# First attention block: who makes chunk 7's products and who sums which key tiles

## The chip, the cores and the metric

The program runs on the eight cores of one Trainium2 chip, each with four of the 32 images, and no core talks to another. Each core has TensorE (matmul), VectorE, ScalarE, GpSimd and SyncE, which issues the DMAs; each works through its own queue in order and waits on semaphores. The metric is the device time in microseconds (us) of the slowest core; lower is better.

## The reference

A depthwise 3x3 convolution whose centre tap is replaced by the input itself, and on its result a self-attention over all positions of an image, with a learned scale and a residual.

```python
def _L0_conv_ref(x, kernel):                      # x: 32 x 56 x 56 x 64
    k = kernel * mask                             # the centre tap is 0
    out = conv_general_dilated(x, k_hwio, padding='SAME', feature_group_count=ch)
    return out + x

def _L1_conv_ref(x, kernel_f, kernel_g, kernel_h, gamma):
    xf = x.reshape(B, N, C)                       # N = 56 * 56 = 3136
    f = einsum('bnc,cd->bnd', xf, kernel_f)       # 64 -> 8
    g = einsum('bnc,cd->bnd', xf, kernel_g)       # 64 -> 8
    h = einsum('bnc,cd->bnd', xf, kernel_h)       # 64 -> 64
    s = einsum('bnd,bmd->bnm', g, f)
    beta = softmax(s, axis=-1)
    o = einsum('bnm,bmc->bnc', beta, h)
    return gamma * o + x
```

## The kernel before

A core holds its four images as two pairs; the 64 channels of both images of a pair fill the 128 partitions. Positions are cut into seven chunks of 448 (`BP`) per pair. The same cut serves the queries: there are 14 blocks (`ALL`), block a being 448 queries of both images of a pair, and in each block the 3136 keys go by in 24 tiles of 128 and a last one of 64 (`FULL` = 24, `UNITS` = 25). A unit (a, m) is one key tile m of one block a.

What a unit does: TensorE makes the scores of the tile into `s_ps` (`scores`, L622 in block 0, L615 later), ScalarE takes their exponential into one of ten tiles of `p` (`exponential`, L826), TensorE multiplies it with the values `h` into `turn_ps` (`weighted`, L665 and L658), and the softmax's denominator is collected by adding the tiles of `p` elementwise: this sum is shared by VectorE (L1141) and GpSimd (`acc_pool`, L1284), joined at tile 22 (`add_pool_sum`, L1112), and ends in `total`. `total` is folded (L1074), spread over partitions by DMAs and inverted. An exponential waits until the tile whose place it takes has been summed.

Block 0 is different, since features and values of the first pair are still being made beside it. For each chunk c: the convolution makes `y`; TensorE makes the features f, g and the values h from `y` into a bank of `acc_ps` (`features`, L536); ScalarE copies the values (`keep_values`, L900); VectorE splits f and g into bf16 parts in `stack` (`split`, six groups of rows, L1013 to L1040); TensorE turns the stack over into `turn_ps` (`turn_features`, L377); ScalarE copies the result into `fg` (`keep_features`, L884), and only then can the tiles of chunk c be scored. Beside units 17 to 19 the second query block is prepared: a sample of scores (L573), its maximum and the shift made from it on VectorE (`shift`, L1047 and L1050), the turn of the queries on TensorE and their copy on VectorE (`keep_queries`, L1056).

The convolution is shared: chunks 1 and 2 on TensorE, 0 and 3 on VectorE, 4, 5, 6 and, in block 0 too, chunk 7 (the first of the second pair) on GpSimd. GpSimd's form is a product of `x` with one tap into `tap_out` and an add into `y` (L1269), eight per chunk. ScalarE makes the products of the first `PRODUCTS` = 24 (chunks 4 to 6, `product`, L858), up to two behind an exponential; the rest GpSimd makes itself (L1264).

The order around the change is written by hand. `EARLY_SUMS` says how many units VectorE has gone through before it splits chunk c + 1. Before the change all tiles of block 0 are summed by VectorE: even ones in `acc_even`, odd ones in `acc_odd` (both SBUF, L1098 and L1101) up to tile 17, then the two are merged (L1092), and tiles 18 to 23 go into the PSUM banks `acc_ps` (L1104), which are free by then; last comes the fold of the left keys (L1068) and the add of the two parts into `total` (L1085). Block 1's preparation (`features` of chunk 7, L536) waits for `total`, as it writes into `acc_ps`. The class `Sums` counts at which value of a semaphore each tile is summed.

## Time and profile before

| | us |
|---|---|
| median of 3 runs | 442.52 |
| lowest and highest | 442.51, 443.33 |
| profiled execution, whole | 443.41 |
| its longest span, core 0 | 441.0 |
| shortest span, core 7 | 437.4 |

| core 0 | busy us | share of the span |
|---|---|---|
| TensorE (PE) | 405.8 | 92% |
| ScalarE (ACT) | 382.6 | 87% |
| VectorE (DVE) | 377.6 | 86% |
| GpSimd (POOL) | 349.0 | 79% |

The span is the time from the first to the last instruction of a core; the whole execution is 2.4 us longer. All four engines are busy for most of the span, so a mean over it says little: what a change in block 0 is worth is read from the waits in that block. The granted TensorE clock is a share of 2.4 GHz; 0.50 is its lower level, 1.2 GHz. In a row with "xN" the second number is the time from the start of the first to the end of the last of N instructions, and what stands in brackets is the idle time ahead of the row and what ended it.

### The profile page before, as it was taken

How to read it: one execution, taken by the hardware profiler on the slowest of the kernel's cores; microseconds unless marked ns; L12 is line 12 of the kernel's file. 1: busy time of each engine (PE TensorE's matmuls, PEld its weight loads, DVE VectorE, ACT ScalarE, POOL GpSimd, SP SyncE). 2: the span in 40 equal slices, each digit the busy share in tenths (PEclk: the TensorE clock that was granted, in tenths of full speed). 3: DMA queues.
4: the chain of work that ended last, by engine and by line, in shares of the span. 5: the costliest groups of instructions: out<-in, count | busy, mean ns of one | idle time of the engine just before them, and what ended most of it. 6: DMA issues, size and time to landing. Idle time of an engine off the chain costs nothing.

```text
span 441.0 us, 11189 instructions; the slowest of 8 cores (437.4 to 441.0 us)
## 1 busy us (share of the span) xinstructions
PE 405.8 (92%) x4295; PEld 174.1 (39%) x4295; DVE 377.6 (86%) x487; ACT 382.6 (87%) x517; POOL 349.0 (79%) x242
## 2 busy tenths in 40 slices
PE   9698799699999999999999999999999999999991
PEld 4344343334434334343343444443444434343440
DVE  5746898887999999999999997999989898999783
ACT  4877377399899998999989999999999999999983
POOL 3988996079799998999989969686867858595872
PEclk9979899799999999999999999999999999999997
DMA  7400000002103011021210211110010111110101
GB/s 186 146 2 1 0 1 1 3 2 54 28 3 73 5 44 38 5 53 25 44 35 4 53 39 43 27 33 24 5 54 6 33 26 33 26 33 26 17 18 38
DMA packets 35418, 14.22 MB, mean 32 GB/s; under 512 B 30624, under 2 KB 35104, under 8 KB 35232
## 3 DMA queue, kind: packets, MB, share of 16 engines
q1 hardware_dynamic: 35360, 13.46, 13.0%
q8 instruction: 35, 0.57, 0.6%
q14 instruction: 23, 0.19, 0.2%
HBM read 6.92 MB, written 3.54 MB: 24 GB/s over the span
## 4 chain that ended last, share of the span: by engine, by line
PE 50%; DVE 22%; ACT 15%; issue 10%; DMA 1%; SPq 1%; DVEq 0%; ACTq 0%
PE turn_ps L658 30%; DVE acc_ps L1141 10%; ACT p L826 9%; PE s_ps L615 8%; PE acc_ps L536 3%; PE turn_ps L665 2%; PE acc_ps L517 2%; DVE acc_ps L1112 2%; DVE total L1141 2%; DMA x<-in_x 1%; DVE stack L1013 1%; ACT o L839 1%; ACT acc_odd L848 1%; DVE acc_ps L1104 1%; PE turn_ps L646 1%
## 5 line engine op out<-in xcount | busy, mean ns | idle before, releaser
L826 ACT ACTIVATE p<-s_ps 128x896 f32<-128x896 f32 x336 | 297.6, 939 | 12.7 <-PE s_ps L622 5.9
L658 PE MATMUL turn_ps<-p,h 64*64 64x448 f32 x2496 | 290.6, 539 | 1.8 <-ACT o L839 1.8
L1141 DVE TENSOR_TENSOR acc_ps<-acc_ps,p 128x896 f32<-128x896 f32 x174 | 191.4, 1100 | 27.5 <-ACT p L826 13.4
L1284 POOL TENSOR_TENSOR acc_pool<-acc_pool,p 128x896 f32<-128x896 f32 x73 | 154.7, 2119 | 16.1 <-ACT p L826 13.8
L615 PE MATMUL s_ps<-fg 51*64 51x448 bf16 x1248 | 122.4, 355 | 2.0 <-ACT p L826 1.4
L658 PEld LDWEIGHTS turn_ps<-p,h 64*64 64x64 f32 x2496 | 92.9, 134 | 65.8 <-issue 42.7
L1269 POOL TENSOR_TENSOR y<-y,tap_out 128x448 f32<-128x448 f32 x70 | 90.1, 1287 | 4.4 <-POOL y L1269 0.5
L615 PEld LDWEIGHTS s_ps<-fg 51*64 51x64 bf16 x1248 | 36.2, 104 | 108.4 <-ACT p L826 93.2
L1284 POOL TENSOR_TENSOR acc_pool<-p 128x896 f32<-128x896 f32 x13 | 27.6, 2123 | 51.3 <-ACT p L826 51.3
L1141 DVE TENSOR_TENSOR acc_ps<-p 128x896 f32<-128x896 f32 x13 | 30.4, 2335 | 2.2 <-DVE stack L1050 1.8
L536 PE MATMUL acc_ps<-w,y 128*128 128x160 f32 (+1 forms) x112 | 18.6, 313 | 8.4 <-DVE total L1141 4.8
L867 ACT ACTIVATE tap_out<-x,taps 128x448 f32<-128x448 f32 x36 | 26.0, 723 | 0.0
L1074 DVE TRANSPOSE_TENSOR_REDUCE den_part<-total 128x28 f32<-128x896 f32 x13 | 23.7, 1820 | 0.0
L665 PE MATMUL turn_ps<-p,h 128*64 128x448 f32 x96 | 23.5, 579 | 0.0
L536 PEld LDWEIGHTS acc_ps<-w,y 128*128 128x128 f32 x112 | 17.3, 206 | 13.2 <-DVE total L1141 8.2
L1013 DVE CAST stack<-acc_ps 128x192 bf16<-128x192 f32 (+1 forms) x56 | 15.3, 315 | 7.5 <-ACT h L900 7.1
L839 ACT ACTIVATE o<-turn_ps,gamma 128x896 f32<-128x896 f32 x13 | 13.1, 1007 | 8.6 <-PE turn_ps L646 8.6
L1264 POOL TENSOR_SCALAR tap_out<-x,taps 128x448 f32<-128x448 f32 x20 | 18.9, 944 | 0.0
L858 ACT ACTIVATE tap_out<-x,taps 128x448 f32<-128x448 f32 x24 | 14.5, 661 | 3.2 <-DMA x<-in_x 3.2
L1269 POOL TENSOR_TENSOR y<-x,tap_out 128x448 f32<-128x448 f32 x10 | 11.7, 1170 | 6.9 <-ACT tap_out L858 6.1
L1291 POOL TENSOR_TENSOR scaled<-o 128x448 f32<-128x448 f32 x13 | 15.1, 1165 | 1.4 <-ACT o L839 1.4
L1306 POOL TENSOR_TENSOR out_block<-scaled,y 128x448 f32<-128x448 f32 x13 | 14.8, 1139 | 1.7
(110 smaller groups left out, 304.7 us busy)
## 6 DMA issues: line engine op xcount, KB each, us to landing
rden<-rden_hop SPq DMA_DIRECT2D x26, 112.0 KB, 3.0
out<-out_block SPq DMA_DIRECT2D x13, 224.0 KB, 2.3
x<-in_x SPq DMA_DIRECT2D x1, 1682.0 KB, 11.7
x<-in_x SPq DMA_DIRECT2D x6, 232.0 KB, 6.2
fg<-stack SPq DMA_TRANSPOSE x52, 2.4
den_terms<-left_hop SPq DMA_DIRECT2D x26, 3.5 KB, 2.1
x<-in_x SPq DMA_DIRECT2D x1, 290.0 KB, 3.3
out<-out_block SPq DMA_DIRECT2D x2, 112.0 KB, 1.7
```

Source lines behind the costliest of these rows:

```text
L536: mm = pe.matmul(made[:, t * FGH:t * FGH + cols], mem.y[:, col:col + KT], mem.w[:, 0:cols], start=True, stop=True)
L615: mm = pe.matmul(mem.s_ps[KH * k:KH * k + KH, u % 2, i, 0:BP], mem.fg[rows, 0, col + KH * k:col + KH * k + KH], g[rows, :], start=True, st ...
L658: mm = pe.matmul(mem.turn_ps[ch, k, 0:BP], mem.h[keys, q, m, ch], mem.p[keys, (a * FULL + m) % SLOTS, i, :], start=(m == 0), stop=(k != i ...
L665: mm = pe.matmul(mem.o_of(a)[ch, 0:BP], mem.h[:, q, m, ch], mem.p[:, (a * FULL + m) % SLOTS, i, :], start=(m == 0), stop=False)
L826: act.activation(mem.p[:, n % SLOTS, :, :], mem.s_ps[:, u % 2, :, 0:BP], ACT.Exp)\
L867: act.activation(grid(mem.tap_out[:, n % TAP_SLOTS, :]), tap_view(mem, B, r, c), ACT.Copy, scale=mem.taps[:, 3 * r + c:3 * r + c + 1]).the ...
L1013: dve.tensor_copy(to, fg[:, :, :, k, :].unsqueeze(3).to_broadcast([128, NT, 2, to.shape[3], FEAT]))\
L1074: dve.tensor_reduce(mem.den_part[:, 0:2 * BP // SQUARE], squares(mem.total.rearrange("p i n -> p (i n)")), AX_X, ALU.add, apply_transpose= ...
L1141: dve.tensor_tensor(to, before, tile, ALU.add).then_inc(s["dve_sums"], 1)
L1264: pool.tensor_scalar(tap, tap_view(mem, B, r, c), mem.taps[:, 3 * r + c:3 * r + c + 1], 0.0, ALU.mult, ALU.add).then_inc(s["products"], 1)
L1269: pool.tensor_tensor(y, y if k else tap_view(mem, B, 1, 1), tap, ALU.add).then_inc(s["conv_pool"], 1)
L1284: pool.tensor_tensor(mem.acc_pool[:, :, :], before, tile, ALU.add).then_inc(s["pool_sums"], 1)
```

## The change

Five things change in block 0, none elsewhere.

- `PRODUCTS` is 32: ScalarE also makes the eight products of chunk 7; `products(2)` stands behind every exponential of these units already and now has work in four more places.
- `pool_units(0)` is [15, 17, 19, 21]: GpSimd sums these four tiles into `acc_pool`, behind chunk 7's eight adds and ahead of chunk 8's first taps.
- A new function `add_even`: GpSimd then adds the merged `acc_even` into `acc_pool`.
- VectorE no longer adds `acc_even` into `total` at the end. It adds GpSimd's sum into `acc_ps` behind tile 22 (`add_pool_sum`), and the add of tile 23 writes `total`. The fold of the left keys comes behind it.
- `EARLY_SUMS` is [0, 4, 5, 7, 10, 14, 0]: the splits of chunks 3, 4, 5 and 6 come after fewer units. With tiles 15 and 17 gone, the alternation of `acc_even` and `acc_odd` goes by a count of its own (`Sums`).

```diff
--- before.py
+++ after.py
@@ -76,10 +76,10 @@
 DVE_CONV = [0, 3]
 POOL_CONV = [4, 5, 6] + list(range(BLOCKS, ALL))
 TAP_SLOTS = 8
-PRODUCTS = 24
+PRODUCTS = 32
 WARMING, WARMING_COLS = 5, 336
 UNITS_AHEAD = 2
-EARLY_SUMS = [0, 4, 7, 9, 12, 16, 0]
+EARLY_SUMS = [0, 4, 5, 7, 10, 14, 0]
 FIRST_IN_BANKS = 18
 EXTRA_AT = 14
 EARLY_EXTRA = {1: 1, 8: 3, 12: 5, 16: 6}
@@ -123,7 +123,7 @@
 def pool_units(a):
 
     if a == 0:
-        return []
+        return [15, 17, 19, 21]
     if a < BLOCKS:
         return [1, 4, 7, 10, 13, 16, 19]
     return [1, 3, 6, 8, 11, 13, 15, 17, 19] if a == BLOCKS else [1, 3, 6, 8, 11, 13, 16, 19]
@@ -171,29 +171,31 @@
 
 
     def __init__(self):
-        self.begin, self.dve, self.pool, self.joined, self.total = {}, {}, {}, {}, {}
+        self.begin, self.dve, self.pool, self.joined, self.total, self.pooled = {}, {}, {}, {}, {}, {}
         d = p = 0
         for a in range(ALL):
             self.begin[a] = d
-            for k, m in enumerate(dve_units(a)):
-                if a == 0:
-                    self.dve[a, m] = m // 2 + 1 if m < 4 else max(m, FIRST_IN_BANKS + 1) - 1 if m >= FIRST_IN_BANKS else m - 1
-                else:
+            if a == 0:
+                early = [m for m in dve_units(a) if m < FIRST_IN_BANKS]
+                late = [m for m in dve_units(a) if m >= FIRST_IN_BANKS]
+                for k, m in enumerate(early):
+                    self.dve[a, m] = k // 2 + 1 if k < 4 else k - 1
+                self.merged = self.dve[a, early[-1]] + 1
+                for k, m in enumerate(late):
+                    self.dve[a, m] = self.merged + max(k, 1) + (m > join_at(a))
+            else:
+                for k, m in enumerate(dve_units(a)):
                     self.dve[a, m] = d + max(k, 1) + (m > join_at(a))
             d = self.dve[a, FULL - 1]
-            if a == 0:
-                d += 1
-                self.dve[a, FULL] = d
-                d += 1
-                self.joined[a] = self.total[a] = d
-            else:
-                self.joined[a] = self.dve[a, join_at(a)] + 1
-                self.total[a] = d
-                d += a < LAST
-                self.dve[a, FULL] = d
+            self.joined[a] = self.dve[a, join_at(a)] + 1
+            self.total[a] = d
+            d += a < LAST
+            self.dve[a, FULL] = d
             for k, m in enumerate(pool_units(a)):
                 p += k > 0
                 self.pool[a, m] = p if k else p + 1
+            p += a == 0
+            self.pooled[a] = p
 
     def of(self, a, m):
         return ("pool_sums", self.pool[a, m]) if (a, m) in self.pool else ("dve_sums", self.dve[a, m])
@@ -1081,33 +1083,35 @@
                 late = mem.acc_ps[:, :, 0:BP]
                 if m == FULL:
                     fold_left(0)
-                    dve.wait_ge(s["dve_sums"], SUMS.joined[0] - 1)
-                    dve.tensor_tensor(mem.total[:, :, :], late, acc[0], ALU.add).then_inc(s["dve_sums"], 1)
                     fold_total(0)
                     return
-                if m in (0, 2):
-                    return
                 if m == FIRST_IN_BANKS:
-                    dve.wait_ge(s["dve_sums"], m - 2)
+                    dve.wait_ge(s["dve_sums"], SUMS.merged - 1)
                     dve.tensor_tensor(acc[0], acc[0], acc[1], ALU.add).then_inc(s["dve_sums"], 1)
+                mine = [n for n in dve_units(0) if (n < FIRST_IN_BANKS) == (m < FIRST_IN_BANKS)]
+                if m not in mine or m == mine[0] or m == 2:
                     return
                 tile = mem.p[:, m % SLOTS, :, :]
-                before = mem.p[:, (m - 1) % SLOTS, :, :]
                 dve.wait_ge(s["exp_done"], m + 1)
                 if m in (1, 3):
+                    before = mem.p[:, m - 1, :, :]
                     dve.tensor_tensor(acc[m // 2], before, tile, ALU.add).then_inc(s["dve_sums"], 1)
                 elif m < FIRST_IN_BANKS:
+                    own = acc[(SUMS.dve[0, m] - 1) % 2]
                     dve.wait_ge(s["dve_sums"], SUMS.dve[0, m] - 2)
-                    dve.tensor_tensor(acc[m % 2], acc[m % 2], tile, ALU.add).then_inc(s["dve_sums"], 1)
+                    dve.tensor_tensor(own, own, tile, ALU.add).then_inc(s["dve_sums"], 1)
                 else:
+                    before = mem.p[:, mine[0] % SLOTS, :, :] if m == mine[1] else late
                     dve.wait_ge(s["dve_sums"], SUMS.dve[0, m] - 1)
-                    dve.tensor_tensor(late, before if m == FIRST_IN_BANKS + 1 else late, tile, ALU.add)\
+                    dve.tensor_tensor(mem.total[:, :, :] if m == FULL - 1 else late, before, tile, ALU.add)\
                         .then_inc(s["dve_sums"], 1)
+                if m == join_at(0):
+                    add_pool_sum(0)
 
             def add_pool_sum(a):
 
                 acc = mem.acc_ps[:, :, 0:BP]
-                dve.wait_ge(s["pool_sums"], SUMS.pool[a, pool_units(a)[-1]])
+                dve.wait_ge(s["pool_sums"], SUMS.pooled[a])
                 dve.wait_ge(s["dve_sums"], SUMS.joined[a] - 1)
                 dve.tensor_tensor(acc, acc, mem.acc_pool[:, :, :], ALU.add).then_inc(s["dve_sums"], 1)
 
@@ -1283,6 +1287,13 @@
                     pool.wait_ge(s["pool_sums"], SUMS.pool[a, m] - 1)
                 pool.tensor_tensor(mem.acc_pool[:, :, :], before, tile, ALU.add).then_inc(s["pool_sums"], 1)
 
+            def add_even():
+
+                pool.wait_ge(s["dve_sums"], SUMS.merged)
+                pool.wait_ge(s["pool_sums"], SUMS.pooled[0] - 1)
+                pool.tensor_tensor(mem.acc_pool[:, :, :], mem.acc_pool[:, :, :], mem.acc_even[:, :, :], ALU.add)\
+                    .then_inc(s["pool_sums"], 1)
+
             def sum_halves(a):
 
                 o = mem.o[:, a % 2, :, :]
@@ -1327,6 +1338,9 @@
                 for B in POOL_CONV[:EARLY_CHUNKS]:
                     for k in range(len(TAPS)):
                         convolve_tap(B, k)
+            for m in pool_units(0):
+                add_up(0, m)
+            add_even()
             for a in range(1, ALL):
                 B = prepared_in(a + 1)
                 for what, n in pool_plan(a):
```

VectorE's order between the split of chunk 2 and that of chunk 4; a split is the rows from the first CAST to the second add with `stack`. Before:

```order
L1040 TENSOR_TENSOR stack<-acc_ps,stack 128x8x8 x2
L1101 TENSOR_TENSOR acc_even<-acc_even,p 128x896
L1101 TENSOR_TENSOR acc_odd<-acc_odd,p 128x896
L1101 TENSOR_TENSOR acc_even<-acc_even,p 128x896
L1013 CAST stack<-acc_ps 128x8x24
L1013 CAST stack<-acc_ps 128x8x3x8
L1031 TENSOR_TENSOR acc_ps<-acc_ps,stack 128x4x2x8 x2
L1013 CAST stack<-acc_ps 128x8x16
L1013 CAST stack<-acc_ps 128x8x2x8
L1040 TENSOR_TENSOR stack<-acc_ps,stack 128x8x8 x2
```

After the change:

```order
L1042 TENSOR_TENSOR stack<-acc_ps,stack 128x8x8 x2
L1102 TENSOR_TENSOR acc_even<-acc_even,p 128x896
L1015 CAST stack<-acc_ps 128x8x24
L1015 CAST stack<-acc_ps 128x8x3x8
L1033 TENSOR_TENSOR acc_ps<-acc_ps,stack 128x4x2x8 x2
L1015 CAST stack<-acc_ps 128x8x16
L1015 CAST stack<-acc_ps 128x8x2x8
L1042 TENSOR_TENSOR stack<-acc_ps,stack 128x8x8 x2
L1102 TENSOR_TENSOR acc_odd<-acc_odd,p 128x896
L1102 TENSOR_TENSOR acc_even<-acc_even,p 128x896
```

The sums of tiles 5 and 6 stood ahead of chunk 3's split and stand behind it.

VectorE's order at the end of block 0, from tile 16's sum; `smax` is the sampled maximum, `fg` the copy of the queries, `den_part` the folds. Before:

```order
L1101 TENSOR_TENSOR acc_even<-acc_even,p 128x896
L1047 TENSOR_REDUCE smax<-turn_ps 128x8
L1050 TENSOR_SCALAR stack<-smax 128x8
L1101 TENSOR_TENSOR acc_odd<-acc_odd,p 128x896
L1092 TENSOR_TENSOR acc_even<-acc_even,acc_odd 128x896
L1056 COPY fg<-turn_ps 128x448
L1104 TENSOR_TENSOR acc_ps<-p 128x2x448
L1104 TENSOR_TENSOR acc_ps<-acc_ps,p 128x2x448 x4
L1068 TENSOR_REDUCE den_part<-p_left 128x14
L1085 TENSOR_TENSOR total<-acc_ps,acc_even 128x896
L1074 TENSOR_REDUCE den_part<-total 128x28
```

After the change:

```order
L1102 TENSOR_TENSOR acc_odd<-acc_odd,p 128x896
L1049 TENSOR_REDUCE smax<-turn_ps 128x8
L1052 TENSOR_SCALAR stack<-smax 128x8
L1090 TENSOR_TENSOR acc_even<-acc_even,acc_odd 128x896
L1058 COPY fg<-turn_ps 128x448
L1106 TENSOR_TENSOR acc_ps<-p 128x2x448
L1106 TENSOR_TENSOR acc_ps<-acc_ps,p 128x2x448
L1116 TENSOR_TENSOR acc_ps<-acc_ps,acc_pool 128x2x448
L1106 TENSOR_TENSOR total<-acc_ps,p 128x896
L1070 TENSOR_REDUCE den_part<-p_left 128x14
L1076 TENSOR_REDUCE den_part<-total 128x28
```

Tile 17's sum ahead of the merge is gone, three of five sums into `acc_ps` are gone, the join with `acc_pool` stands ahead of the last tile, and `total` is that tile's sum.

ScalarE's order from the copy of chunk 1's `y`; `tap_out` is a product for GpSimd, `p` an exponential, `h` values, `fg` turned features. Before:

```order
L900 COPY h<-acc_ps 128x384
L858 ACTIVATE tap_out<-x,taps 128x448 x2
L826 ACTIVATE p<-s_ps 128x896 x2
L884 COPY fg<-turn_ps 128x2x448
L900 COPY h<-acc_ps 128x384
L826 ACTIVATE p<-s_ps 128x896
L884 COPY fg<-turn_ps 128x2x448
L826 ACTIVATE p<-s_ps 128x896
L906 COPY h<-s_ps 128x128
L900 COPY h<-acc_ps 128x384
```

After the change:

```order
L828 ACTIVATE p<-s_ps 128x896
L860 ACTIVATE tap_out<-x,taps 128x448 x2
L828 ACTIVATE p<-s_ps 128x896
L886 COPY fg<-turn_ps 128x2x448
L902 COPY h<-acc_ps 128x384
L860 ACTIVATE tap_out<-x,taps 128x448 x2
L828 ACTIVATE p<-s_ps 128x896
L886 COPY fg<-turn_ps 128x2x448
L860 ACTIVATE tap_out<-x,taps 128x448 x2
L828 ACTIVATE p<-s_ps 128x896
L908 COPY h<-s_ps 128x128
L902 COPY h<-acc_ps 128x384
L860 ACTIVATE tap_out<-x,taps 128x448 x2
```

Four pairs of products are new, each behind an exponential (tiles 5, 6, 7 and 8).

## Rows read from the trace of the kernel before

**Rows 1.** Spans of the cores and mean granted TensorE clock.
```profile
core 0: 441.0 us, clock 0.973
...
core 6: 439.8 us, clock 0.976
```

**Rows 2.** Instructions of PE, 39 to 69 us: start, us, engine, line, what.
```profile
39.98 0.61 PE L377 MATMUL turn_ps<-ident_b,stack 128*128 128x128 bf16 x8 [1.50 <-DVE stack L1040]
...
47.59 0.87 PE L377 MATMUL turn_ps<-ident_b,stack 128*128 128x128 bf16 x8 [3.01 <-DVE stack L1040]
...
55.17 1.18 PE L536 MATMUL acc_ps<-w,y 128*128 128x160 f32 x8
...
67.75 0.61 PE L377 MATMUL turn_ps<-ident_b,stack 128*128 128x128 bf16 x8 [0.18 <-DVE stack L1040]
```

**Rows 3.** Instructions of DVE, 39 to 48 us.
```profile
39.75 1.97 DVE L1101 TENSOR_TENSOR acc_even<-acc_even,p 128x896 f32<-128x896 f32 x1
...
43.58 2.02 DVE L1101 TENSOR_TENSOR acc_even<-acc_even,p 128x896 f32<-128x896 f32 x1
45.52 0.61 DVE L1013 CAST stack<-acc_ps 128x192 bf16<-128x192 f32 x2
...
47.09 0.36 DVE L1040 TENSOR_TENSOR stack<-acc_ps,stack 128x64 bf16<-128x64 f32 x2
```

**Rows 4.** Instructions of ACT, 37 to 50 us.
```profile
37.69 1.23 ACT L858 ACTIVATE tap_out<-x,taps 128x448 f32<-128x448 f32 x2
...
41.64 0.48 ACT L900 COPY h<-acc_ps 128x384 f32<-128x384 f32 x1
...
48.49 0.91 ACT L884 COPY fg<-turn_ps 128x896 bf16<-128x896 bf16 x1 [4.74 <-PE turn_ps L377]
```

**Rows 5.** Instructions of POOL, 39 to 94 us.
```profile
39.64 6.95 POOL L1269 TENSOR_TENSOR y<-y,tap_out 128x448 f32<-128x448 f32 x4 [0.49 <-POOL y L1269]
...
71.88 1.14 POOL L1269 TENSOR_TENSOR y<-y,tap_out 128x448 f32<-128x448 f32 x1
91.06 2.10 POOL L1284 TENSOR_TENSOR acc_pool<-p 128x896 f32<-128x896 f32 x1 [18.04 <-ACT p L826]
```

**Rows 6.** Instructions of DVE, 72 to 86 us.
```profile
72.19 0.88 DVE L1050 TENSOR_SCALAR stack<-smax 128x8 bf16<-128x8 f32 x1
...
76.58 4.71 DVE L1104 TENSOR_TENSOR acc_ps<-acc_ps,p 128x896 f32<-128x896 f32 x4
...
82.16 1.09 DVE L1085 TENSOR_TENSOR total<-acc_ps,acc_even 128x896 f32<-128x896 f32 x1
83.29 1.81 DVE L1074 TRANSPOSE_TENSOR_REDUCE den_part<-total 128x28 f32<-128x896 f32 x1
```

**Rows 7.** Instructions of ACT, 69 to 73 us: the exponentials of tiles 18 to 21.
```profile
69.66 3.35 ACT L826 ACTIVATE p<-s_ps 128x896 f32<-128x896 f32 x4
```

**Rows 8.** Instructions of PE, 79 to 86 us.
```profile
83.31 2.24 PE L536 MATMUL acc_ps<-w,y 128*128 128x160 f32 x8 [3.60 <-DVE total L1085]
```

**Rows 9.** Instructions of POOL and DVE in block 2, 118 to 122 us.
```profile
118.14 2.10 POOL L1284 TENSOR_TENSOR acc_pool<-p 128x896 f32<-128x896 f32 x1 [2.09 <-ACT p L826]
120.19 2.00 POOL L1269 TENSOR_TENSOR y<-y,tap_out 128x448 f32<-128x448 f32 x1
...
118.39 2.80 DVE L1141 TENSOR_TENSOR acc_ps<-p 128x896 f32<-128x896 f32 x1 [0.20 <-DVE stack L1050]
```

**Rows 10.** Busy time by stretch: from:to, length, each engine, clock, DMA.
```profile
47.60:52.00 4.40, 4.40 (x22) 2.65 (x22) 3.43 (x3) 2.31 (x4) 4.32 (x4) 0.63 0.00 0
...
83.30:85.00 1.70, 1.69 (x6) 1.69 (x7) 1.70 (x1) 0.00 (x0) 0.00 (x0) 0.50 0.00 0
```

**Rows 11.** `total` of blocks 0 and 1 on DVE, core 0, then core 6 twice.
```profile
111.80 1.09 DVE L1141 TENSOR_TENSOR total<-acc_ps,p 128x896 f32<-128x896 f32 x1
...
82.19 1.09 DVE L1085 TENSOR_TENSOR total<-acc_ps,acc_even 128x896 f32<-128x896 f32 x1
...
110.52 1.09 DVE L1141 TENSOR_TENSOR total<-acc_ps,p 128x896 f32<-128x896 f32 x1
```

## The prediction

> **What bounds the kernel now.** I read the spans of the eight cores first, then TensorE's queue over the first block, then the three engines that feed it, and last the stretches with the granted clock. The reader is to see that only the first 113 us are open to this change. On core 0 block 1's `total` is complete at 111.80 + 1.09 = 112.89 us and the span is 441.0, so 328.1 us follow; on core 6 it is 110.52 + 1.09 = 111.61 and 439.8, so 328.2 [rows 1, 11]. Two cores that differ by 1.3 us there differ by the same at the end. Whatever the change wins before block 1's `total` therefore reaches the end whole, and nothing else of the program moves.
>
> In those first 113 us TensorE stands still twice for VectorE on core 0, the slowest core. At 44.58 it has nothing to do until chunk 3's stack is split, and resumes at 47.59 after 3.01 us [rows 2]. VectorE was late since three sums stood ahead of the split, the first at 39.75 and the third at 43.58, each near 2.0 us, and the split ran only from 45.52 to 47.45 [rows 3]. From 79.71 it waits 3.60 us for `total`, which VectorE ends at 83.25 after a chain of five sums, the fold of the left keys and the add of `total` [rows 6, 8]. After each of the two stalls the granted clock is at its lower level, 1.2 GHz: 0.63 as a mean over 47.6 to 52, 0.50 over 83.3 to 85 [rows 10].
>
> **How the two engines hold each other.** This decides the sizes. In block 2 VectorE's sum of two SBUF tiles starts at 118.39, right behind a GpSimd sum of 118.14, and takes 2.80 instead of the 1.09 of row 111.80 [rows 11]; the GpSimd add behind it, at 120.19, takes 2.00 instead of its usual 1.14 [rows 9]. Read as turns: GpSimd holds until 120.24, VectorE then works for 0.95, GpSimd then for 1.1. The first block agrees: four GpSimd adds beside three sums take 6.95, so 1.74 each [rows 5], and the sums 1.97 and 2.02 [rows 3]. Even the small write of the shift at 72.19 takes 0.88 and ends with the GpSimd add that runs from 71.88 to 73.02 [rows 5, 6]. A sum with one operand in PSUM pays nothing: four in 4.71 [rows 6].
> The Trainium skill, SBUF — State Buffer, section Who interferes with whom, says that VectorE with two SBUF inputs, or a copy-like operation in a two-port mode, and GpSimd take a shared port in turns for a whole instruction each. By that rule, the trace agrees (2.80 instead of 1.09), the end of the first block below comes at 80.9; with ports that never collide it would come at 77.5.
>
> **The change part by part.**
> *VectorE, earlier splits.* Tiles 5 and 6 leave the place ahead of chunk 3's split, so one sum stands there and not three. The split then waits for ScalarE's copy of chunk 3's values.
> *ScalarE, eight more products.* They go in pairs behind the exponentials of tiles 5, 6, 7 and 8. A pair costs 1.14 us from start to start (37.69 to the next exponential at 38.83) [rows 4], four pairs 4.56. ScalarE had 4.74 idle ahead of the copy at 48.49 [rows 4], and that idle hides most of them; without it they would all count. The first pair moves the copy of chunk 3's values, which ended at 41.64 + 0.48 = 42.1 [rows 4], to 42.86. So split 3 runs 42.9 to 44.84 (1.94 long, as from 45.52 to 47.45) [rows 3], and TensorE turns chunk 3 at 44.87 instead of 47.59: 2.7 us sooner, with no stall of 3 us, so at the full clock.
> From there step by step: turn and features (0.6 and 1.18, overlapping [rows 2]) end 46.5. ScalarE: copy 46.3, pair 47.4, exponential 48.3, two copies 48.9, pair 50.0, exponential of tile 9 at 50.9. TensorE now waits 1.1 for that one, a new small stall. Split 4 waits for the values and runs 48.98 to 50.9; turn 4 at 51.3.
> *GpSimd, no products of its own.* Chunk 7 is eight adds of 1.1. Beside VectorE's sums 5 to 9 each pair of add and sum takes about 2.05, and the eight end at 59.2. But each sum now meets an add: 7, 8, 9 run 50.9 to 56.9 and split 5 ends 58.8; turn 5 at 58.9. Then GpSimd is idle and sums 10 to 13 take 1.0 each; split 6 runs 63.2 to 65.15 and turn 6 starts at 65.2 instead of 67.75 [rows 2]. Mid-block gain: 2.55. The exponentials of tiles 18 to 21, one each 0.81 us [rows 7], start behind the copy of chunk 6 at 67.05 instead of 69.66: 19 ends 68.8, 21 ends 70.4.
> *The end of the block.* VectorE loses five steps (15, 17, 19, 21 and the separate add into `total`) and gains one (the join). It now waits for GpSimd, which makes four sums of 2.1 each (2.12 over the row of block 2, from 118.14 on, and over 91.06) [rows 5, 9]. The first, 15 with 17, fits in 64.4 to 66.5. Then, by turns:
> GpSimd +19: 68.85 to 70.95. The shift's write comes at 69.4 and is held until 71.05. GpSimd +21: to 73.15; the merge of even and odd is held behind it, 73.2 to 74.15. GpSimd adds the merged sum: 74.25 to 76.35. VectorE's 18 with 20, two SBUF inputs, comes at 74.5 and is held to 76.35, ends 77.3. Then +22 at 77.4, the join at 78.6, `total` at 79.8, each 1.2 apart, done 80.9. That is 10.5 us behind tile 21's exponential, against 83.25 - 73.0 = 10.2 before: the end of the block gains nothing by itself, although VectorE has four steps fewer. The tail is not VectorE's work any more but five turns of a shared port. What is queued behind the join is `total`, the folds and split 7, and TensorE waits for them.
> TensorE ends its last product at about 78.1 (turn of the queries held to 71.1 by the shift, the first scores of block 1 to 74.5 by the queries) and waits 2.8 instead of 3.6.
> *Clock.* A stall of 1.50 at 38.5 was followed by full-speed turns [rows 2], stalls of 3.01 and 3.60 by the low level [rows 8, 10]. 2.8 is nearest to 3.01, so I take the lower level again after it, and leave block 1 as long as before: 29.65 from `total` to `total` on core 0 (83.25 to 112.89 [rows 6, 11]). The other end is core 6, where the clock fell later and stayed low for a shorter time: 83.28 to 111.61, 28.33 [rows 11]; so the bound is 1.3 more.
> *Fold of the left keys.* It (0.9 us, between 81.29 and 82.16 [rows 6]) moves behind `total`, ahead of the fold of 1.81 [rows 6]. Split 7 at the low clock waits for features and values (2.24 [rows 8] plus 0.48, both behind `total`), which covers the two folds (2.7): nothing. At full clock it would cost about 1.0 of what that clock gives back.
>
> **Sum.** `total` of block 0 at 80.9 instead of 83.25: 2.35 less, of which 2.55 to 2.7 are the mid-block split and about -0.3 the end. The profiled execution took 443.41 us, 2.4 more than its longest span. 443.41 - 2.35 = 441.06. The median of the runs shown, 442.52, is 0.89 below that execution, so the same sum against the median is 440.2. All times below are against the median. A measurement of this kernel can tell 0.2%, 0.9 us, from no change.
>
> **Rivals.**
> *The turns fall kindly.* If the shift's write is not held (it comes while GpSimd is idle), the merge goes at 70.95, GpSimd's third sum at 71.9, the fourth 74.9 to 77.0, `total` at 79.3. Gain 4.0: 438.5, and with 1.3 from the clock 437.2. For it: 0.5 us of shift in exp 19 or in the sample is enough. Against: tile 19's exponential and the sample are 0.1 us apart and both hang on the same turn 6. If no operation were held at all, GpSimd's last three sums would run back to back from 68.85 to 75.2, the join end at 76.4 and `total` at 77.5: a gain of 5.75, 436.8. The 2.80 of rows 9 speaks against it.
> *ScalarE becomes the bound in the middle.* The products' 4.56 are almost its whole idle time there, 4.74 [rows 4]. If each copy for VectorE comes a pair later still (h of chunks 3 and 4 are both behind one), the mid-block gain is gone: `total` at 80.9 + 2.5 = 83.4, and 442.5, no change. Against: in my steps TensorE waits 1.1 for it once, no more.
> *Slower: GpSimd's chain is the bound.* Between tile 21's exponential and `total` 10.2 + 2.55 = 12.75 us are free before the kernel loses. My steps take 10.5. A further hold there costs 2.1 of GpSimd and 0.95 of VectorE. With one the gain is 2.35 - 3.05 = -0.7, still within the 0.9; with two it is slower by 3.75: 446.3. The chain decides from the second on. For it: four VectorE operations are issued while GpSimd works. Against: I have counted all three holds that the order allows, and a fourth needs exponentials later than the rows give.
>
> **How the numbers follow.** My forecast, 440.2, has 0.46, with its own range of 439.1 to 441.5. Kinder turns, with either clock, 0.26 (437.2 to 439); no holds at all 0.06; ScalarE as the bound and no change 0.14; the GpSimd chain, slower, 0.08. The range from 436.8 to 442.5 leaves out most of the last case and the best of the others, some 2 in 10 with what I have not thought of. Faster than 441.6 I hold for 0.77: the first three cases; within 0.2% for 0.15; slower for 0.08.
>
> **What would show it.** No stall of 3 us ahead of turn 3, and the full clock from 45 to 60. Split 3 at 42.9, turn 6 at about 65.2. Sums 7 to 9 near 2.0 each, 10 to 13 near 1.0. GpSimd's four sums after 64 us, with the shift's write, the merge and 18 with 20 each longer than alone. `total` of block 0 near 80.9 on the core that was slowest, block 1's `total` 28.3 to 29.7 later, 328.1 us to the end. I am wrong if the end of the block takes far less or more than 10.5 us from tile 21's exponential, if the clock stays full after `total`, or if another core, which now has the least favourable clock in the first 30 us, ends at another place than core 0 did.

## The result and the profile after

| | before | after |
|---|---|---|
| device time, median | 442.52 us | 438.39 us |
| lowest and highest | 442.05, 443.33 | 437.09, 460.04 |
| ratio, 95% interval | | 0.9899 (0.9884 to 0.9913) |
| profiled execution | 443.41 us | 438.14 us |
| longest and shortest span | 441.0, 437.4 | 436.4, 433.8 |

The kernel is 1.0% faster: 4.1 us, where 2.3 were forecast. The whole range, 436.8 to 442.5, held it; the forecast's own range, 439.1 to 441.5, did not. In some executions a pair or a die of cores works at a lower clock all through (the 460.04 is one): the ratios leave such executions out, the spans below leave such cores out (on the chip of the first four experiments they are those of cores 4 to 7, as cores 0 to 3, which its ratios hold, were a little slow in all its executions), and a dash in the table of experiments stands where the kernel before had no execution without them.

The slowest core is now core 7. Its turn of chunk 2 stands at 40.70 us, at 39.98 on core 0 before [rows 2], so 0.72 lies ahead of the change. Lines after the change are numbered 2 to 4 higher (`total` L1106, in later blocks L1145; GpSimd's sums L1288, its last add L1294).

TensorE's instructions on core 7 (start, us, engine, line, what, idle ahead of it), to be set beside [rows 2, 8]:

```profile
40.70 0.61 PE L379 MATMUL turn_ps<-ident_b,stack 128*128 128x128 bf16 x8 [1.50 <-DVE stack L1042]
45.73 0.87 PE L379 MATMUL turn_ps<-ident_b,stack 128*128 128x128 bf16 x8 [0.35 <-DVE stack L1042]
52.08 0.36 PE L624 MATMUL s_ps<-fg 51*128 51x448 bf16 x2 [1.03 <-ACT p L828]
52.38 0.62 PE L379 MATMUL turn_ps<-ident_b,stack 128*128 128x128 bf16 x8
59.32 0.88 PE L379 MATMUL turn_ps<-ident_b,stack 128*128 128x128 bf16 x8
65.32 0.61 PE L379 MATMUL turn_ps<-ident_b,stack 128*128 128x128 bf16 x8
...
79.38 1.22 PE L538 MATMUL acc_ps<-w,y 128*128 128x160 f32 x8 [1.93 <-DVE total L1106]
```

The stall of 3.01 ahead of chunk 3's turn is 0.35. The 3.60 ahead of the features of chunk 7 is 1.93 here, and 1.1 on core 5 (below). Cores 1 to 6 have a stall that cores 0 and 7 lack: 2.2 us ahead of the turn of chunk 6, and behind it the granted clock fell on all six (mean 0.60 to 0.71 over the 2.5 us behind it). Core 4:

```profile
63.35 0.61 PE L379 MATMUL turn_ps<-ident_b,stack 128*128 128x128 bf16 x8 [2.20 <-DVE stack L1042]
```

The end of block 0 on VectorE, core 7, beside [rows 6]:

```profile
69.75 1.42 DVE L1052 TENSOR_SCALAR stack<-smax 128x8 bf16<-128x8 f32 x1
71.07 1.08 DVE L1090 TENSOR_TENSOR acc_even<-acc_even,acc_odd 128x896 f32<-128x896 f32 x1
72.07 0.38 DVE L1058 COPY fg<-turn_ps 128x448 bf16<-128x448 bf16 x1
72.37 2.68 DVE L1106 TENSOR_TENSOR acc_ps<-p 128x896 f32<-128x896 f32 x1
...
77.03 1.10 DVE L1116 TENSOR_TENSOR acc_ps<-acc_ps,acc_pool 128x896 f32<-128x896 f32 x1 [0.77 <-POOL acc_pool L1294]
78.23 1.09 DVE L1106 TENSOR_TENSOR total<-acc_ps,p 128x896 f32<-128x896 f32 x1
...
84.38 0.19 DVE L1052 TENSOR_SCALAR stack<-acc_ps 128x8 bf16<-128x8 f32 x1
```

And on GpSimd and ScalarE of the same core, beside [rows 5, 7]:

```profile
65.06 2.08 POOL L1288 TENSOR_TENSOR acc_pool<-p 128x896 f32<-128x896 f32 x1 [5.69 <-ACT p L828]
69.04 5.06 POOL L1288 TENSOR_TENSOR acc_pool<-acc_pool,p 128x896 f32<-128x896 f32 x2 [1.90 <-ACT p L828]
71.27 2.83 POOL L1288 TENSOR_TENSOR acc_pool<-acc_pool,p 128x896 f32<-128x896 f32 x1
74.24 2.76 POOL L1294 TENSOR_TENSOR acc_pool<-acc_pool,acc_even 128x896 f32<-128x896 f32 x1
...
67.22 3.35 ACT L828 ACTIVATE p<-s_ps 128x896 f32<-128x896 f32 x4
```

(The third row is the second of the two sums in the row above it, by itself.) The reader is to see who starts first. VectorE's write of the shift, eight columns that take 0.19 in block 1 (84.38), takes 1.42: it is held until GpSimd's sum of tile 19 is done at about 71.1. The next instruction in VectorE's queue, the merge, starts at 71.07 and takes its usual 1.08. GpSimd's sum of tile 21 starts at 71.27, 0.20 behind the merge, and is held: 2.83. Its exponential had ended at 70.57, but the program also makes it wait for the sum of tile 19. `total` is complete at 79.32, so 8.75 us behind that exponential.

On core 5 the merge goes first as well, for another reason:

```profile
69.41 0.25 DVE L1052 TENSOR_SCALAR stack<-smax 128x8 bf16<-128x8 f32 x1
69.56 1.08 DVE L1090 TENSOR_TENSOR acc_even<-acc_even,acc_odd 128x896 f32<-128x896 f32 x1
...
67.54 2.08 POOL L1288 TENSOR_TENSOR acc_pool<-acc_pool,p 128x896 f32<-128x896 f32 x1 [3.78 <-ACT p L828]
70.16 2.43 POOL L1288 TENSOR_TENSOR acc_pool<-acc_pool,p 128x896 f32<-128x896 f32 x1 [0.54 <-ACT p L828]
...
68.36 1.73 ACT L828 ACTIVATE p<-s_ps 128x896 f32<-128x896 f32 x2 [0.90 <-PE s_ps L624]
```

The write is hardly held (0.25), and tile 21's exponential ends at 70.09, when the merge has begun. Cores 0 and 7 end the block like core 7, cores 1 to 6 like core 5; when the kernel was run again it was six like core 7 and two like core 5. From turn 6 to the end of `total` both take 14.0 to 14.1.

For a balance over the program I cut each core's profiled execution at four events. Means over the eight cores, in us:

| | turn 2 to turn 6 | turn 6 to end of `total` 0 | to end of `total` 1 | rest |
|---|---|---|---|---|
| before | 28.59 | 15.55 | 29.05 | 328.19 |
| after | 26.51 | 14.03 | 28.02 | 328.87 |
| difference | -2.08 | -1.52 | -1.03 | +0.68 |

The sum is -3.95; turn 2 was another 0.84 sooner in that execution, which I do not count: it lies ahead of the change, and between the cores of one execution it differs by 4.4.

### The profile page after: what moved, and what is told of

Same layout as the page of the kernel before. It is cut to its first block, busy times and chain, and to the rows that moved or that the text cites. A ratio compares the mean times of both kernels' runs of the same rounds, so it can differ in the third digit from the quotient of the medians.

```text
span 436.4 us, 11189 instructions; the slowest of 8 cores (433.8 to 436.4 us)
## 1 busy us (share of the span) xinstructions
PE 403.6 (92%) x4295; PEld 172.0 (39%) x4295; DVE 374.6 (86%) x483; ACT 386.7 (89%) x525; POOL 347.2 (80%) x238
## 4 chain that ended last, share of the span: by engine, by line
PE 47%; DVE 19%; ACT 19%; issue 9%; POOL 2%; DMA 2%; SPq 1%; DVEq 0%; ACTq 0%; POOLq 0%
PE turn_ps L660 28%; DVE acc_ps L1145 11%; ACT p L828 11%; PE s_ps L617 8%; PE acc_ps L538 2%; ACT tap_out L860 2%; PE turn_ps L667 2%; DVE acc_ps L1116 2%; PE acc_ps L519 2%; DMA x<-in_x 2%; DVE total L1145 2%; ACT o L841 1%; ACT acc_odd L850 1%; PE turn_ps L648 1%; ACT tap_out L869 1%
## 5 line engine op out<-in xcount | busy, mean ns | idle before, releaser
L1145 DVE TENSOR_TENSOR acc_ps<-acc_ps,p 128x896 f32<-128x896 f32 x174 | 191.4, 1100 | 26.9 <-ACT p L828 12.8
L1288 POOL TENSOR_TENSOR acc_pool<-acc_pool,p 128x896 f32<-128x896 f32 x75 | 159.6, 2128 | 18.3 <-ACT p L828 15.8
L1288 POOL TENSOR_TENSOR acc_pool<-p 128x896 f32<-128x896 f32 x14 | 29.6, 2118 | 44.4 <-ACT p L828 44.4
L1145 DVE TENSOR_TENSOR acc_ps<-p 128x896 f32<-128x896 f32 x13 | 30.8, 2369 | 1.9 <-DVE stack L1052 1.4
L869 ACT ACTIVATE tap_out<-x,taps 128x448 f32<-128x448 f32 x36 | 26.0, 723 | 0.0
L1015 DVE CAST stack<-acc_ps 128x192 bf16<-128x192 f32 (+1 forms) x56 | 15.4, 317 | 10.1 <-ACT h L902 9.6
L1076 DVE TRANSPOSE_TENSOR_REDUCE den_part<-total 128x28 f32<-128x896 f32 x13 | 23.6, 1812 | 0.0
L538 PE MATMUL acc_ps<-w,y 128*128 128x160 f32 (+1 forms) x112 | 16.9, 294 | 7.0 <-DVE total L1145 5.1
L860 ACT ACTIVATE tap_out<-x,taps 128x448 f32<-128x448 f32 x32 | 19.5, 666 | 4.1 <-DMA x<-in_x 4.1
L538 PEld LDWEIGHTS acc_ps<-w,y 128*128 128x128 f32 x112 | 15.7, 190 | 11.8 <-DVE total L1145 8.5
L1116 DVE TENSOR_TENSOR acc_ps<-acc_ps,acc_pool 128x896 f32<-128x896 f32 x14 | 15.4, 1100 | 2.1 <-POOL acc_pool L1294 0.8
```

The source lines that it names most:

```text
L538: mm = pe.matmul(made[:, t * FGH:t * FGH + cols], mem.y[:, col:col + KT], mem.w[:, 0:cols], start=True, stop=True)
L860: act.activation(grid(mem.tap_out[:, n % TAP_SLOTS, :]), tap_view(mem, B, r, c), ACT.Copy, scale=mem.taps[:, 3 * r + c:3 * r + c + 1]).the ...
L869: act.activation(grid(mem.tap_out[:, n % TAP_SLOTS, :]), tap_view(mem, B, r, c), ACT.Copy, scale=mem.taps[:, 3 * r + c:3 * r + c + 1]).the ...
L1076: dve.tensor_reduce(mem.den_part[:, 0:2 * BP // SQUARE], squares(mem.total.rearrange("p i n -> p (i n)")), AX_X, ALU.add, apply_transpose= ...
L1116: dve.tensor_tensor(acc, acc, mem.acc_pool[:, :, :], ALU.add).then_inc(s["dve_sums"], 1)
L1145: dve.tensor_tensor(to, before, tile, ALU.add).then_inc(s["dve_sums"], 1)
```

## The experiments

Theory A at the start: three separate parts, the middle of block 0 (splits), its end (GpSimd's sums) and block 1's clock; ScalarE's products are hidden. The rivals are in the expectations. Each execution's time is that of its slowest core, which varies by some 2 us with the place where the clock falls, so beside the ratio I give the median span of the cores over all runs (24 to 116 spans) minus that of the kernel before on the same chip, and for the profiled execution the stretches of the table above (means of eight cores, of four in "splits only, again"). The first four kernels below, up to products and sums, ran on one chip; changed again, splits with sums, queries first, and merge in the banks (VectorE alone) on a second; splits only again and the other three on a third. The stretches of before are those of the first profile throughout.

| kernel | ratio (95%) | median span against before | turn 2 to 6 | turn 6 to `total` 0 | `total` 0 to 1 |
|---|---|---|---|---|---|
| before | 1 | 0 | 28.59 | 15.55 | 29.05 |
| changed (first; again) | 0.9899; 0.9900 (0.9885 to 0.9915) | -5.1 (again) | 26.51; 25.65 | 14.03; 14.01 | 28.02; 28.24 |
| products only | 0.9987 (0.9967 to 1.0007) | -0.6 | 29.84 | 14.94 | 28.73 |
| splits only (first; again) | 0.9886 (0.9849 to 0.9923) | -5.15; -4.75 | 23.59; 23.51 | 16.43; 16.34 | 29.42; 29.14 |
| products, splits | 0.9904 (0.9866 to 0.9942) | -3.8 | 26.40 | 15.31 | 28.67 |
| products, sums | 0.9936 (0.9914 to 0.9958) | -2.3 | 28.52 | 14.02 | 28.21 |
| splits, sums | 0.9973 (0.9963 to 0.9983) | -1.2 | 23.64 | 19.93 | 28.81 |
| queries first | 0.9951 (0.9938 to 0.9965) | -2.35 | 25.86 | 15.77 | 28.81 |
| merge in banks, VectorE alone | 0.9891 (0.9871 to 0.9911) | -6.7 | 23.46 | 15.02 | 28.87 |
| busy in the stall | - | -2.4 | 28.76 | 15.69 | 26.88 |
| merge in banks, changed kernel | - | -5.3 | 26.21 | 13.15 | 27.99 |
| merge in banks, VectorE, busy | - | -6.7 | 23.53 | 14.93 | 28.02 |

### Parts alone

**Splits only.** The kernel before with one line changed:

```diff
-EARLY_SUMS = [0, 4, 7, 9, 12, 16, 0]
+EARLY_SUMS = [0, 4, 5, 7, 10, 14, 0]
```

> The kernel before with the new places of the splits alone: VectorE splits chunks 3 to 6 sooner, GpSimd still makes chunk 7's products, VectorE still makes all sums. Theory A (the middle and the end of block 0 are two separate gains): the stall of 3 us ahead of turn 3 goes, turn 6 starts 2 to 2.6 us sooner, the end of the block stays as long as before (about 10.2 us from tile 21's exponential to total), so 440.0 to 441.0 against 442.5. Rival B (the end of the block alone sets the time, GpSimd's chain of products for chunk 7 or VectorE's sums catch up what the middle wins): total of block 0 moves by under 0.5 us and the time stays at 442.3 to 442.7.

Measured: 0.9886, span -5.15. The rival (no change) falls, but so does theory A's size: this one line is worth all that the whole change is worth, as far as kernels on two chips can be compared (-5.1 and -5.15; 0.9899 and 0.9886). Core 5 of its profile:

```profile
37.99 0.61 PE L377 MATMUL turn_ps<-ident_b,stack 128*128 128x128 bf16 x8 [1.50 <-DVE stack L1040]
42.52 0.88 PE L377 MATMUL turn_ps<-ident_b,stack 128*128 128x128 bf16 x8
...
61.57 0.61 PE L377 MATMUL turn_ps<-ident_b,stack 128*128 128x128 bf16 x8 [0.64 <-DVE stack L1040]
...
77.97 2.24 PE L536 MATMUL acc_ps<-w,y 128*128 128x160 f32 x8 [4.44 <-DVE total L1085]
```

Two products of GpSimd's own on that core, the second held by VectorE's sums, and one of these sums:

```profile
60.56 0.64 POOL L1264 TENSOR_SCALAR tap_out<-x,taps 128x448 f32<-128x448 f32 x1
...
62.39 2.40 POOL L1264 TENSOR_SCALAR tap_out<-x,taps 128x448 f32<-128x448 f32 x1
...
63.28 1.08 DVE L1101 TENSOR_TENSOR acc_odd<-acc_odd,p 128x896 f32<-128x896 f32 x1
```

Turn 6 stands 23.6 behind turn 2, in the changed kernel 24.6 (core 7) to 27.0 (core 5). The 0.35 ahead of turn 3 and the 1.03 for the exponential are not there: they belong to the products. At the end it waits 4.44 for `total`, the most of all kernels that leave GpSimd out of the sums.

> The kernel before with the new places of the splits alone, once more, now beside the three below. Theory B (what the products cost the middle is about what GpSimd's sums give the end): ratio 0.987 to 0.991, the same as the changed kernel's 0.990 within 0.2%. Rival (the 0.9886 of the first comparison was the chip's): 0.993 or more.

The span is 4.75 under that of before, on the third chip: theory B holds, the splits alone equal the changed kernel to within what the spans can tell.

**Products only.**

```diff
-PRODUCTS = 24
+PRODUCTS = 32
```

> The kernel before with chunk 7's eight products on ScalarE alone; splits and sums stay. Theory A: the stall ahead of turn 3 stays about 3 us (three sums still stand ahead of the split), GpSimd's adds are done sooner but nobody waits for them, ScalarE's 4.56 us of products lie in its idle time: 442.2 to 443.2. Rival B (ScalarE's products delay its copies for VectorE by more than its idle time hides): 443.5 to 445. Rival C (a freed GpSimd shortens VectorE's sums enough to move the splits): 440 to 441.

0.9987: no change that can be told; 441.9 in the terms of 442.5, just under theory A's 442.2. The middle got 1.25 longer and the end 0.6 shorter, since VectorE's last sums meet no GpSimd work.

**Products and splits**, the changed kernel without GpSimd's sums:

> The changed kernel without GpSimd's sums: products and splits are new, VectorE makes all sums of block 0. Theory A (middle gain stands alone): the middle of the changed kernel, so turn 6 within 0.5 us of it, but the end of the block about 10.2 us behind tile 21's exponential and not 8.75: 439.5 to 440.5, some 1.5 over the changed kernel. Rival B (the sums on GpSimd bring nothing, since their chain is as long as VectorE's was): within 0.5 us of the changed kernel's 438.4.

By the stretches theory A holds: the middle is that of the changed kernel (26.40 and 26.51), the end 1.3 longer. By the time it does not: 0.9904 is 438.3 in the terms of 442.5, -3.8 is 438.7, both inside rival B's 438.4 plus or minus 0.5 and under theory A's 439.5. The 1.3 between -3.8 and the changed kernel's -5.1 is between two chips, and the ratios don't show it. Against splits only on the same chip, adding the products makes the kernel 1.35 slower by these spans, 0.6 by those of cores 0 to 3; the ratios can't tell the two apart. In the profiles the middle is 2.8 longer, the end 1.1 shorter.

**Products and sums**, with the old splits:

> The changed kernel with the old places of the splits: products and GpSimd's sums are new. Theory A: the stall of about 3 us ahead of turn 3 stays, the end of the block is shorter by about 1.5 us (8.75 us from tile 21's exponential to total): 440.5 to 441.5. Rival B (the splits carry no gain of their own): 438.2 to 439.

-2.3, so 440.2 in the terms of 442.5, a little under theory A's 440.5 to 441.5. By the ratio it is 439.7 (438.7 to 440.7), between theory A and rival B. The stretches are theory A's: the stall ahead of turn 3 is 2.86 as a mean, the end of the block as short as in the changed kernel (14.02).

**The changed kernel again, and splits with sums** (products back on GpSimd, `PRODUCTS = 24`):

> The changed kernel itself, unchanged, beside the kernel before and the three below on one chip, so that it can be set against the splits alone (ratio 0.9886 in their own comparison). Theory A (the three parts add up: splits, products, sums): clearly faster than the splits alone, ratio 0.984 to 0.987. Theory B, formed after the first four runs (ScalarE's products take back from the middle what GpSimd's sums give at the end): ratio 0.988 to 0.991, no better than the splits alone.

> The changed kernel with chunk 7's products back on GpSimd: splits and GpSimd's four sums are new. With the splits alone GpSimd is busy with chunk 7 until about 70 us, so its four sums and the add of the merged sum (five of 2.1 to 2.7 us) can't begin before. Theory B: the middle is as with the splits alone (turn 6 near 61.6), but total of block 0 comes only at 81 to 84 us: 442 to 447 in the terms of a kernel before of 442.5, ratio 1.00 to 1.01. The products are then what has to be moved to make the sums possible, and cost what the sums bring. Rival: the sums hide behind VectorE's, and the time is that of the splits alone (0.988) or better.

0.9900 and 0.9973. Theory B holds in both; the second time is a little under what was expected (`total` 0 comes at 80.8 to 81.7 us, inside the expected 81 to 84 or just ahead of it). The middle is that of splits only, and then VectorE and TensorE wait for GpSimd. Its core 5, POOL, DVE and PE:

```profile
69.78 2.09 POOL L1288 TENSOR_TENSOR acc_pool<-p 128x896 f32<-128x896 f32 x1
72.02 4.28 POOL L1288 TENSOR_TENSOR acc_pool<-acc_pool,p 128x896 f32<-128x896 f32 x2
76.44 2.07 POOL L1294 TENSOR_TENSOR acc_pool<-acc_pool,acc_even 128x896 f32<-128x896 f32 x1
...
78.54 1.10 DVE L1116 TENSOR_TENSOR acc_ps<-acc_ps,acc_pool 128x896 f32<-128x896 f32 x1 [9.23 <-POOL acc_pool L1294]
...
80.89 2.23 PE L538 MATMUL acc_ps<-w,y 128*128 128x160 f32 x8 [8.75 <-DVE total L1106]
```

So the three parts are not a sum. Sums on GpSimd cost 3.8 without the products (from about -5 to -1.2) and bring up to 1.3 with them; the products cost 0.6 to 1.35 without the sums. Together the two are worth about nothing over the splits.

### Which engine goes next

**Queries first.** In the changed kernel, one call moved ahead of the merge:

```diff
                 if m == FIRST_IN_BANKS:
+                    if query_in(0) is not None:
+                        keep_queries(query_in(0))
                     dve.wait_ge(s["dve_sums"], SUMS.merged - 1)
                     dve.tensor_tensor(acc[0], acc[0], acc[1], ALU.add).then_inc(s["dve_sums"], 1)
...
-                elif (a, m) == (0, FIRST_TURN - 1) and Q is not None:
-                    keep_queries(Q)
```

> The changed kernel with VectorE's copy of the queries ahead of the merge of even and odd, and not behind it. In the changed kernel the merge went right behind the held write of the shift (71.07 us on core 7) and GpSimd's sum of tile 21 behind the merge. Theory: an operation that is queued directly behind a held one goes before GpSimd's next; with the copy between them the merge is held behind GpSimd's sum of tile 21, and total comes 1.0 to 2.1 us later, ratio 0.3 to 0.5% above that of the changed kernel in this comparison. Rival: which engine comes first goes by when their inputs are ready alone, no change (under 0.3 us of total) or a little sooner since the queries' scores start earlier.

0.9951 beside 0.9900: 2.3 us slower by the ratios, at the upper edge of what was expected, and 2.75 by the spans. The turn 6 to `total` stretch is 1.76 longer, within the expected 1.0 to 2.1; block 1 is 0.6 longer, as the stall ahead of the features of chunk 7 is 3.6 again (3.2 on one core) and the granted clock fell behind it on all eight cores. Core 5, DVE and then POOL:

```profile
67.94 1.41 DVE L1052 TENSOR_SCALAR stack<-smax 128x8 bf16<-128x8 f32 x1
69.92 0.39 DVE L1058 COPY fg<-turn_ps 128x448 bf16<-128x448 bf16 x1 [0.57 <-PE turn_ps L379]
70.23 2.26 DVE L1092 TENSOR_TENSOR acc_even<-acc_even,acc_odd 128x896 f32<-128x896 f32 x1
72.60 3.02 DVE L1108 TENSOR_TENSOR acc_ps<-p 128x896 f32<-128x896 f32 x1
...
67.23 4.32 POOL L1288 TENSOR_TENSOR acc_pool<-acc_pool,p 128x896 f32<-128x896 f32 x2 [3.77 <-ACT p L828]
72.57 2.09 POOL L1294 TENSOR_TENSOR acc_pool<-acc_pool,acc_even 128x896 f32<-128x896 f32 x1 [1.03 <-DVE acc_even L1092]
```

VectorE now has 0.57 us without work behind the held write, as the copy waits for TensorE. GpSimd's sum of tile 21 begins in that gap, ahead of the merge, and the merge takes 2.26 instead of 1.08. From tile 21's exponential (68.77 here) to the end of `total` (79.22) it is 10.45 us: the 10.5 that the prediction had worked out for the changed kernel.

The run shows what the order of the two is worth. It does not show the theory's reason, that an operation right behind a held one goes first, since in both kernels the one that starts first is also the one that is not held. On core 7 of the changed kernel the theory fails in the middle of the block:

```profile
53.14 2.02 DVE L1102 TENSOR_TENSOR acc_even<-acc_even,p 128x896 f32<-128x896 f32 x1
55.08 2.02 DVE L1102 TENSOR_TENSOR acc_odd<-acc_odd,p 128x896 f32<-128x896 f32 x1
...
54.35 1.80 POOL L1273 TENSOR_TENSOR y<-y,tap_out 128x448 f32<-128x448 f32 x1
```

The sum of 55.08 stands right behind a held one and is held again, by a GpSimd add that started at 54.35. "Who starts first" fits these rows too, but not every one: GpSimd's product of 62.39 with the splits alone (above) had started when VectorE's sum of 63.28 went past it in 1.08. Why is open.

### The end of the block

**Merge in the banks, VectorE alone.** The splits alone, and the end written anew: the merge goes into the PSUM banks, tiles 18 to 22 are added there one by one, and the add of tile 23 writes `total`; the fold of the left keys stands behind it.

```diff
-                    dve.tensor_tensor(acc[0], acc[0], acc[1], ALU.add).then_inc(s["dve_sums"], 1)
-                    return
+                    dve.tensor_tensor(late, acc[0], acc[1], ALU.add).then_inc(s["dve_sums"], 1)
...
-                    dve.tensor_tensor(late, before if m == FIRST_IN_BANKS + 1 else late, tile, ALU.add)\
+                    dve.tensor_tensor(mem.total[:, :, :] if m == FULL - 1 else late, late, tile, ALU.add)\
...
                     fold_left(0)
-                    dve.wait_ge(s["dve_sums"], SUMS.joined[0] - 1)
-                    dve.tensor_tensor(mem.total[:, :, :], late, acc[0], ALU.add).then_inc(s["dve_sums"], 1)
```

> The kernel before with the new splits, GpSimd keeping chunk 7's products and making no sums, and VectorE's end of block 0 written anew: the merge of even and odd goes into the PSUM banks, tiles 18 to 22 are added there one by one, the last into total, and the fold of the left keys goes behind total. That is one operation and a fold fewer ahead of total (1.09 + 0.93 us). Theory B: VectorE alone sets the end of block 0 there (it is busy without a gap from 57 us to total), so total comes 1.5 to 2.2 us sooner than with the splits alone, and the ratio to before is 0.983 to 0.986, better than both kernels. Rival: tile 22's exponential and its sum come late enough that the chain is not the bound; gain under 0.5 us, ratio 0.987 to 0.989.

The span is 6.7 under that of before, the changed kernel's 5.1 on the same chip; the stretch to `total` is 1.4 shorter than with the splits alone. Theory B is missed: `total` came a little less sooner than the expected 1.5 to 2.2, and the ratio, 0.9891 instead of 0.983 to 0.986, can't be told from the changed kernel's 0.9900, since the intervals overlap. The device time is the slowest core's, and its cores lie further apart (431.5 to 437.6): TensorE's stall ahead of the features of chunk 7 is 2.33, and the granted clock fell behind it on all eight cores (means of 0.54 to 0.76 over 76 to 82 us).

**Merge in the banks, changed kernel.** The same merge with GpSimd's four sums kept and its last add left out.

> The changed kernel with the merge of even and odd written into the PSUM banks, tiles 18, 20 and 22 added there, and GpSimd's add of the merged sum left out (four sums stay on GpSimd). Theory (the end of block 0 is a chain of operations that hold each other: merge, GpSimd's add of 2.8, join, total): without GpSimd's last add the join goes right behind its fourth sum, total 0.8 to 2 us sooner, ratio 0.986 to 0.989. Rival (VectorE has the same number of steps and is the chain): no change, 0.990.

`total` 0 came 0.9 sooner, as expected of the chain, and the span is hardly shorter (-5.3, beside -5.1 on another chip). The forecast ratio can't be checked. In the profile the gain was given back: block 1 takes 28.0 as in the changed kernel, and on five of the eight cores the clock fell behind TensorE's wait for `total` 1 (on one of eight in the changed kernel). On core 3 that block 2 took 29.55 instead of 27.98. Wait and granted clock of core 3:

```profile
104.80 2.17 PE L537 MATMUL acc_ps<-w,y 128*128 128x160 f32 x8 [1.88 <-DVE total L1146]
...
104.00:112.00 8.00, 7.20 (x64) 0.79 0.15 37
```

### The price of the clock

**Busy in the stall.** The kernel before with matmuls that nobody reads ahead of the wait for `total` 0:

```diff
                 if step_at(a, "features", m):
+                    if a == 1:
+                        for _ in range(6):
+                            pe.matmul(mem.turn_ps[0:CH, 1, 0:WARMING_COLS], mem.ones[:, :],
+                                      mem.ones[:, 0:1].to_broadcast([128, WARMING_COLS]), start=True, stop=True)
                     pe.wait_ge(s["dve_sums"], SUMS.total[a - 1])
```

> The kernel before with six matmuls of 336 columns that nobody reads in TensorE's stall ahead of features(7) (3.6 us on core 0); they end before total is there. They prices the clock alone: no wait of the program is shorter. Theory (the lower clock after this stall costs 1.3 to 1.4 us, block 1 28.3 instead of 29.65): the granted clock stays full from 83 to 86 us, total of block 1 1.0 to 1.4 us sooner, ratio 0.997 to 0.998. Rival (the lost clock is hidden behind the exponentials, or comes back at a later stall): ratio 0.999 to 1.001.

Spans -2.4, block 1 26.88 as a mean instead of 29.05: the lower clock behind this one stall costs 2.2 us, more than the 1.0 to 1.4 expected, and the rival falls. Core 5:

```profile
79.19 3.62 PE L721 MATMUL turn_ps<-ones 128*64 128x336 f32 x12
83.25 1.22 PE L536 MATMUL acc_ps<-w,y 128*128 128x160 f32 x8 [0.44 <-DVE total L1089]
...
88.08 1.10 DVE L1145 TENSOR_TENSOR acc_ps<-p 128x896 f32<-128x896 f32 x1 [0.20 <-DVE stack L1054]
...
88.44 2.69 POOL L1288 TENSOR_TENSOR acc_pool<-p 128x896 f32<-128x896 f32 x1 [14.28 <-ACT p L830]
```

The eight matmuls of the features take 1.22 and not 2.24 [rows 8]. In the changed kernel's core 5 the clock is full there too, and still its block 1 takes 28.0:

```profile
77.87 1.22 PE L538 MATMUL acc_ps<-w,y 128*128 128x160 f32 x8 [1.11 <-DVE total L1106]
...
83.29 2.82 DVE L1145 TENSOR_TENSOR acc_ps<-p 128x896 f32<-128x896 f32 x1 [0.20 <-DVE stack L1052]
...
83.06 2.09 POOL L1288 TENSOR_TENSOR acc_pool<-p 128x896 f32<-128x896 f32 x1 [3.98 <-ACT p L828]
...
105.86 1.22 PE L538 MATMUL acc_ps<-w,y 128*128 128x160 f32 x8 [1.87 <-DVE total L1145]
```

With the fold of the left keys behind `total`, VectorE's first sum of block 1 comes 5.48 us behind the end of `total` 0 instead of 4.88. GpSimd's first sum comes 5.2 behind it in both. So GpSimd is first by 0.23, where VectorE was first by 0.36, and VectorE's sum takes 2.82 instead of 1.10. The next blocks start the same way (2.80 in [rows 9]) and take 27.98 each. That the held sum is what makes 28.0 of 26.9 is read from these two kernels, which differ in more than the fold; no kernel was run with the fold alone moved. Two others fit it: the next one below, with the fold behind `total` and the clock full, takes 28.0, and core 0 of products and splits, with the fold ahead and the clock full, 27.3.

**Merge in the banks, VectorE alone, busy in the stall** (four such matmuls):

> The splits alone with the merge in the banks (0.9891 to before in its comparison, the least device time so far) and four matmuls of 336 columns that nobody reads in TensorE's stall ahead of features(7), which is 2.3 us there. Theory: the full clock stays and block 1 is 1.0 to 1.4 us shorter on the cores where the clock fell; ratio 0.985 to 0.988. Rival: the clock falls on other cores or elsewhere instead, no gain, 0.989 or more.

Span -6.7, no more than without them on another chip. Block 1 is 28.0 on all eight cores (28.87 as a mean without them), so the clock was kept and block 1 is shorter by 0.9, nearly as the theory has it; on core 0 it fell behind block 1 instead, and block 2 took 29.53, as the rival has it. Device time 437.96, beside 437.95 of "merge in the banks, changed kernel" on the same chip: no version here beats the changed kernel by an amount that the device time can tell. Two of these median spans are 1.6 us shorter. Not tried: the same with the fold back ahead of `total`.

## Why the prediction was right or wrong, point by point

- **Turn 3 without its stall, turn 6 sooner: right on the slowest core, short on six others.** On core 7 turn 3 stands 5.03 behind turn 2 (4.89 worked out), turn 4 11.7 (11.3), turn 5 18.6 (18.9), turn 6 24.6 (25.2), and the new wait for the exponential is 1.03 (1.1). The gain is 2.08 as a mean and 2.94 when run again; 2.55 was forecast. On cores 1 to 6 of the first profile turn 6 stands 27.0 behind turn 2, with the stall of 2.2 ahead of it: turn 2 came early there while GpSimd's adds ended at the same time as on core 7 (59.4), so VectorE's sums met them for longer. The prediction had no such stall, nor the lower clock behind it.
- **"Eight more products mostly hidden": sized from the wrong side.** They were, in the new order's own steps. But set against the same splits without them they make the middle 2.8 us longer, of which 0.5 (turn 3) and 1.1 (the exponential) are ScalarE's. The rest is not laid out step by step by a run; GpSimd's adds then stand back to back (seven in 11.5 us), where with its own products VectorE met them less often.
- **The end of the block at 10.5 us: this is the step that failed.** It put GpSimd's sum of tile 21 ahead of the merge, as if turns alternated strictly. Measured are 8.75 on core 7 and 7.7 on core 5. On core 7, and on 8 of the 16 cores of the two profiles, the write was held as the prediction said, and the merge still started 0.2 ahead of that sum, which has to wait for its own sum of tile 19. On the other eight, like core 5, tile 21's exponential ended after the merge had begun, since TensorE came 0.9 late for it; there the first rival, "the turns fall kindly", is what happened, with the write hardly held and `total` 14.0 behind turn 6 (14.1 in its sum). With GpSimd's sum first the 10.5 came true. That each holds the other for whole instructions was right, and is what the Trainium skill says in SBUF — State Buffer, section Who interferes with whom; the trace agrees (1.42 for a write of eight columns). By that section of the Trainium skill whoever issues first gets the pair, where the prediction read turns; 71.07 ahead of 71.27 agrees, the product of 62.39 does not. One reading has no ground in its row: "a sum with one operand in PSUM pays nothing" is taken from a stretch in which GpSimd was idle ([rows 5], 18.04 us ahead of 91.06). The changed kernel shows it: the join at 77.03 took 1.10 while GpSimd made a product from 76.98 and an add from 77.69.
- **The lower clock behind the last stall: wrong, as a result of that step.** The stall was 1.93 or 1.1 and not 2.8. Over the two profiles the clock fell behind 1.9 three times of eight, behind 1.1 never of eight.
- **Block 1 as long as before, bound 1.3 more: mis-sized.** It is 1.03 shorter. The clock alone is worth 2.2, and about 1.1 of it seems to go to the moved fold, which the prediction had put at "about 1.0 of what that clock gives back"; the held first sum is the likely way.
- **Nothing behind block 1's `total` moves: off by 0.68.** Block 4 (from `total` to `total`) takes 28.34 instead of 27.98 in every kernel with GpSimd's sums in block 0, and 27.98 in those without (two cores of products and splits took 28.1 and 28.3). VectorE, core 5, before and after:

```profile
172.99 2.45 DVE L1141 TENSOR_TENSOR acc_ps<-p 128x896 f32<-128x896 f32 x1 [0.55 <-DVE stack L1050]
...
172.93 3.51 DVE L1145 TENSOR_TENSOR acc_ps<-acc_ps,p 128x896 f32<-128x896 f32 x3 [0.46 <-ACT p L828]
```

  Before, VectorE pauses 0.55 ahead of the first sum of block 4 where other blocks have 0.20, and the sum is held for that much less (2.45 and not 2.80), so nothing is lost. After, the pause stands ahead of the fourth sum, where nothing hides it: 0.46, where the sums around it follow each other without one. Why VectorE pauses at all is open. Another 0.18 of the mean is one core whose clock fell in block 2; the last 0.14 I can't place.
- **The slower rival and ScalarE as the bound**: neither occurred in the changed kernel. GpSimd as the bound is what splits with sums shows, with 15.4 us from tile 21's exponential.

In sum: middle -2.1 (forecast -2.55), end -1.5 (+0.2 to 0.3), block 1 -1.0 (0), rest +0.7 (0). The time lies in the first rival's range, 437.2 to 439, and not in the forecast's own. That it lies there is in part luck: of the rival's 4.0 for `total` 3.6 were measured, and of its 1.3 for the clock 1.0 in block 1, of which 0.7 was lost again where the prediction expected nothing to move.

## What to carry to other kernels

When a change has parts, run each alone before you credit the whole: here one line of it (which sums stand ahead of a split) gave all, and two larger parts paid for each other. A sum by steps must also ask what the same order would do without the added work, not only what that work costs in the new one. A stage that ends sooner does not shorten the next one (28.0 us per block here) and may move a stall to where the clock falls. Where two engines hold each other, ask which of the two starts first, and what the program makes each wait for besides its input.

## What the runs showed of the hardware

- A VectorE operation on two SBUF tiles and a GpSimd one hold each other for whole instructions: the merge started 0.20 ahead of GpSimd's sum (71.07, core 7) and took 1.08, the sum 2.83; where GpSimd's sum had started first the merge took 2.26. A held instruction ahead in the queue gives no precedence (the sum of 55.08, held for 2.02). One row doesn't fit "who starts first": the product of 62.39, passed by a sum of 63.28.
- 3.62 us of matmuls in a 4 us stall kept the granted clock at 2.4 GHz and took 2.2 us off the block behind it. Behind stalls of 2.3 us (merge in the banks) the granted clock fell on all eight cores, behind 2.2 ahead of turn 6 (changed kernel, first profile) on all six; in the changed kernel's two profiles behind 1.9 three times of eight, behind 1.1 never of eight. Stalls of the same length, 1.9 us, went both ways, and behind one of 3.10 us (products and splits, core 0) the clock stayed full:

```profile
80.13 1.22 PE L536 MATMUL acc_ps<-w,y 128*128 128x160 f32 x8 [3.10 <-DVE total L1085]
```

- GpSimd's product of 448 columns takes 0.64 alone and 2.40 when held (core 5, splits only).
